# Subject matrices gathered raw and multiplied in 32x32 tiles, GpSimd left with gathers only, MLP weights loaded slice by slice, and unread products in the first four attention tiles

## The edit

- A gather per tile (`subject`) fetches each sequence's raw L0 and L1 matrices. VectorE adds the identity to L1, TensorE multiplies the two in 32x32 tiles along the diagonal of a PSUM bank that was zeroed once, and ScalarE copies the block diagonal out. `select` and `blocks` are gone; `mix` has three PSUM banks.
- GpSimd computes nothing: rotary tables and all eight weight rests go to VectorE, `V1M` to ScalarE. It issues 16 subject gathers ahead of the cache gathers.
- The MLP weights lie slice by slice (gate, up, down and adapters of one 128-wide slice together), their load begins after the broadcast of the block rows, and TensorE waits for each slice's rest on its own in the first MLP; four rests are made while that MLP runs.
- Four rotated-query buffers in place of two: queries of tiles 2 and 3 are rotated before attention begins.
- `fill(n)` issues n bf16 matmuls of 512 columns whose product nobody reads, 51 in all, between the steps of the first four tiles.
- The block rows are transposed on TensorE before their round trip through HBM, and two index steps move one pair later.

```diff
+            def subject(n):
+                g.indirect_dma_start(WSEL[:, n, :], None, layers, bass.IndirectOffsetOnAxis(SIDX[:, n:n + 1], 0)).then_inc(s_wsel[n // 2], 16)
-            def select(i):                      # GpSimd
-            def rope_tables(tc, ts, a, done):   # GpSimd; now the same on VectorE
-            def rest_piece(i):                  # GpSimd
-            def part_v(k):                      # GpSimd
+            pool.wait_ge(s_sidx, 1)
+            subject(0)
+            subject(1)
+            window_blocks()
+            for n in range(2, NQ):
+                subject(n)
             pool.wait_ge(s_oidx, 1)
-            old(0)
-            select(2)
-            old(1)
-            select(3)
-            rope_tables(TCQ, TSQ, 0, s_tcq)
-            old(2)
-            old(3)
-            for i in range(NPIECE // 2):
-                rest_piece(i)
+            for k in range(SQ):
+                old(k)
...
+            def matrices(p):                    # ScalarE
+                act.wait_ge(s_mp, p + 1)
+                wait(act, s_x2p, 2 * p - 4)
+                a.activation(BD[p % 3][:].rearrange("p t c -> p (t c)"), PS[:, MATS[p % 2], 0:2 * P], ACT.Copy).then_inc(s_bd, 1)
+            def last_values(k):                 # ScalarE
+                wait(act, s_av, k)
+                for b in range(QB):
+                    m = a.activation(V1M[:, b, :], KV1[k % SQ][:, P:KV], ACT.Copy, scale=cc(C_BLK + b))
+                m.then_inc(s_vm, 1)
...
-            def blocks(p):                      # VectorE
+            def second_layers(p):               # VectorE
+                dve.wait_ge(s_wsel[p], 32)
+                w1 = WSEL[:, 2 * p:2 * p + 2, T:2 * T]
+                v.tensor_tensor(w1, w1, cc(C_I32, T).unsqueeze(1).broadcast_to([P, 2, T]), ALU.add).then_inc(s_w1i, 1)
...
             rope_q(1)
-            for p in range(3, NPAIR):
+            q_sum(3)
+            rope_q(2)
+            q_sum(4)
+            rope_q(3)
+            for p in range(5, NPAIR):
                 q_sum(p)
-                if p > 3:
-                    rest_piece(p)
             q_inverse(SQ, NQ, 2)
+            rest_piece(0)
+            rest_piece(1)
...
+            def matrices(p):                    # TensorE
+                pe.wait_ge(s_w1i, p + 1)
+                wait(pe, s_bd, p - 1)
+                for n in (2 * p, 2 * p + 1):
+                    for first in (True, False):
+                        for b in range(QB):
+                            rows = slice(T * b, T * b + T)
+                            left = WSEL[rows, n, 0:T] if first else C[rows, C_I32:C_I32 + T]
+                            m = mm(PS[rows, MATS[p % 2], P * (n % 2) + T * b:P * (n % 2) + T * b + T], left, WSEL[rows, n, T:2 * T], start=first, stop=not first)
+                m.then_inc(s_mp, 1)
...
+            def fill(n):
+                for _ in range(n):
+                    mm(PS[:, 1, :], consts16[:, 0:P], consts16[:, 0:4 * P], start=True, stop=True)
...
+            fill(4)
             keys_t(0)
+            fill(4)
             scores(0)
             keys_t(1)
+            fill(3)
             scores(1)
+            fill(6)
             probs_t(0)
+            fill(3)
             weigh_v(0)
...
-            pe.wait_ge(s_wrd, NPIECE // 2)
-            pe.wait_ge(s_wrp, NPIECE // 2)
```

More of the change, by code:

```diff
@@ L39, with piece @@
 BIG = 280000.0
[L42 to L47, removed]
+W_AG, W_AU, W_F = 0, 2 * P, 4 * P
+F_G, F_U, F_BG, F_BU, F_D, F_AD = 0, 2 * P, 4 * P, 5 * P, 6 * P, 8 * P
+FCOLS = 9 * P
+W_BD = W_F + NF * FCOLS
 WCOLS = W_BD + D
-NPIECE = 8
-PIECE = WCOLS // NPIECE
+def piece(f):
+    return slice(0 if f == 0 else W_F + FCOLS * f, WCOLS if f == NF - 1 else W_F + FCOLS * (f + 1))
 C_ID = 0
@@ L60 @@
 C_SGN = C_INV + HALF
-C_ONE = C_SGN + HD
-C_S32 = C_ONE + P
+C_S32 = C_SGN + HD
 C_N16 = C_S32 + 2
@@ L132, in two_pi_parts, with build @@
     return float(c1), float(c2), float(c3)
-def build(nc, x, small, ints, wqkv, wo, wmlp, kvpool, windows, consts, later, window, pick, out, knew, valid, blocks_of):
+def build(nc, x, small, ints, wqkv, wo, wmlp, kvpool, windows, consts, later, window, pick, layers, out, knew, valid, blocks_of):
     ctx = ExitStack()
@@ L180, in build @@
         X = sb("X", [P, NQ, D])
-        SEL = [sb(f"SEL_{i}", [P, 2, NQ, T]) for i in range(2)]
+        WSEL = sb("WSEL", [P, NQ, 2 * T])
         TCK = sb("TCK", [P, NQ, 2, HALF])
         TSK = sb("TSK", [P, NQ, 2, HALF])
-        first_end = at[0] = max(at[0], shared + 28 * 1024 + 1024)
+        first_end = at[0] = max(at[0], shared + 27 * 1024)
         WQKV = sb("WQKV", [P, 2, 4 * P])
@@ L201, in build @@
         OH = sb("OH", [2 * T, NQ], F32R)
-        BD = [sb(f"BD_{i}", [P, 2, QB, T]) for i in range(3)]
+        BD = [sb(f"BD_{i}", [P, 2, P]) for i in range(3)]
         SQK = [sb(f"SQK_{i}", [P, 2 * G, HD]) for i in range(2)]
@@ L228, in build @@
         BWA = sb("BWA", [P, 2])
+        TWT = sb("TWT", [TWN + WSLOT, B])
         BWU = sb("BWU", [P, 1])
@@ L243, in build @@
         OWL = sb("OWL", [B, TWN * BLOCK], place=late - 4128)
-        NONE_ = sb("NONE", [P, B + NQ], place=sqq_at)
+        NONE_ = sb("NONE", [P, B + NQ])
         at[0] = shared
-        QR = [sb(f"QR_{i}", [P, H, HD]) for i in range(2)]
+        QR = [sb(f"QR_{i}", [P, H, HD]) for i in range(SQ)]
         QA = sb("QA", [P, H, HD])
@@ L260, in build @@
         OT = sb("OT", [P, 2, QB, T])
-        V1M = [sb(f"V1M_{i}", [P, QB, P]) for i in range(2)]
+        V1M = sb("V1M", [P, QB, P])
         first_end = max(first_end, at[0])
@@ L286, in build @@
         s_xl = [sem(f"s_xl{i}") for i in range(SQ)]
-        s_raw = [sem(f"s_raw{i}") for i in range(NPIECE)]
+        s_raw = [sem(f"s_raw{i}") for i in range(NF)]
         s_row = [sem("s_row0"), sem("s_row1")]
@@ L290, in build @@
             "s_set", "s_idx", "s_widx", "s_tw", "s_arg", "s_trg", "s_tck", "s_tcq"))
[L291 to L294, removed]
+        s_w1, s_cjp, s_sidx, s_cj, s_zero, s_w1i, s_mp, s_vm = (sem(n) for n in (
+            "s_w1", "s_cjp", "s_sidx", "s_cj", "s_zero", "s_w1i", "s_mp", "s_vm"))
+        s_bd, s_x2p, s_xt, s_kvp, s_vc, s_sqk, s_ssk, s_rtk, s_rot, s_rs, s_kn = (sem(n) for n in (
+            "s_bd", "s_x2p", "s_xt", "s_kvp", "s_vc", "s_sqk", "s_ssk", "s_rtk", "s_rot", "s_rs", "s_kn"))
+        s_twp, s_twt = sem("s_twp"), sem("s_twt")
+        s_wsel = [sem(f"s_wsel{i}") for i in range(NPAIR)]
         s_kst = [sem(f"s_kst{i}") for i in range(3)]
@@ L299, in build @@
             "s_qp", "s_qc", "s_sqq", "s_ssq", "s_rtq", "s_riq", "s_qr"))
-        s_wh, s_wrd, s_wrp = sem("s_wh"), sem("s_wrd"), sem("s_wrp")
+        s_wh, s_wr = sem("s_wh"), sem("s_wr")
         s_old = [sem(f"s_old{i}") for i in range(SQ)]
         s_new = [sem(f"s_new{i}") for i in range(SQ)]
-        s_kt, s_kts, s_sc, s_sc3, s_mx, s_ex, s_ri, s_pr, s_ptp, s_pta, s_ptd = (sem(n) for n in (
-            "s_kt", "s_kts", "s_sc", "s_sc3", "s_mx", "s_ex", "s_ri", "s_pr", "s_ptp", "s_pta", "s_ptd"))
-        s_vm, s_av, s_ot, s_wo, s_x3 = (sem(n) for n in ("s_vm", "s_av", "s_ot", "s_wo", "s_x3"))
+        s_kt, s_kts, s_sc, s_sc3, s_mx, s_ex, s_ri, s_pr, s_ptp, s_pta, s_ptb, s_ptd = (sem(n) for n in (
+            "s_kt", "s_kts", "s_sc", "s_sc3", "s_mx", "s_ex", "s_ri", "s_pr", "s_ptp", "s_pta", "s_ptb", "s_ptd"))
+        s_av, s_ot, s_wo, s_x3 = (sem(n) for n in ("s_av", "s_ot", "s_wo", "s_x3"))
         s_xh, s_xr = sem("s_xh"), sem("s_xr")
@@ L332, in unit @@
             return (ring_at(k) + gp, KEYS * b) if b < 3 else (ring_at(k) + 2, KEYS * gp)
+        MIX = (0, 1, 4)
+        MATS = (5, 6)
         block = ctx.enter_context(nc.Block())
@@ L343, in _ @@
                     sp.dma_start(WQKV[:], wqkv).then_inc(s_wqkv, 16)
-                if i == 1:
+                if i == 3:
                     sp.dma_start(LATER[:].rearrange("p a i w -> p (a i w)"), later).then_inc(s_later, 16)
-            for i in range(NPIECE):
-                cols = slice(PIECE * i, PIECE * i + PIECE)
+            sp.wait_ge(s_kvm, 1)
+            sp.dma_start(valid, KVM[:]).then_inc(s_kvd, 16)
+            sp.wait_ge(s_brow, 16)
+            for i in range(NF):
+                cols = piece(i)
                 sp.dma_start(WRAW[:, cols], wmlp[:, cols]).then_inc(s_raw[i], 16)
-                if i == 0:
-                    sp.wait_ge(s_kvm, 1)
-                    sp.dma_start(valid, KVM[:]).then_inc(s_kvd, 16)
                 if i == 1:
@@ L389, in _, with window_blocks @@
             g = nc.gpsimd
-            pool.wait_ge(s_widx, 1)
-            g.indirect_dma_start(TWI[:], None, windows, bass.IndirectOffsetOnAxis(WIDX[:], 0)).then_inc(s_tw, 16)
-            def select(i):
[L395 to L398, removed]
-            def rope_tables(tc, ts, a, done):
[L402 to L405, removed]
+            def window_blocks():
+                pool.wait_ge(s_widx, 1)
```

(181 more changed lines are left out.)

110 lines of the change are left out of this document (37 added, 73 removed).

## The program it belongs to

```python
w = L0_weights[subj]                                  # (64, 32, 32), 8 subjects
x = x + einsum('bct,bcd->bdt', x, w) + bias[subj][:, :, None]
x = x + einsum('bct,bcd->bdt', x, L1_weights[subj])
q, k, v = x @ Wq.T, x @ Wk.T, x @ Wv.T                # 8 query heads, 4 key heads, 32 wide
q, k = rope(rms(q), pos), rope(rms(k), pos)           # pos = kv_lens + 0..31
k_blocks, v_blocks = scatter(k, v at block_table[pos // 16], pos % 16)
p = softmax(q @ gathered_k.T * scale, last 128 keys only)
x = x + (p @ gathered_v) @ Wo.T
h = silu(lora(x, Wg, Ag, Bg)) * lora(x, Wu, Au, Bu)   # 256 -> 1024
x = x + lora(h, Wd, Ad, Bd)                           # 1024 -> 256
```

## The kernel as it stood

| | us |
|---|---|
| three runs | 472.11, 466.54, 465.56 (median 466.54) |
| profiled execution: its own time, span | 469.13, 467.3 |
| TensorE busy | 407.8 (87%) |
| VectorE busy | 265.2 (57%) |
| GpSimd busy | 188.5 (40%) |
| ScalarE busy | 175.9 (38%) |
| mean granted TensorE clock | 0.94 |

### Profiler output for the unedited kernel

One profiled execution on the slowest core, in us unless ns is written; L12 is line 12 of the kernel. 1 busy time (PEld: TensorE's weight loads), 2 busy tenths in 40 slices (PEclk: granted clock), 3 DMA queues, 4 the chain that ended last, 5 costly groups with the idle time before them and its releaser, 6 DMA issues.

```text
span 467.3 us, 8264 instructions
## 1 busy us (share of the span) xinstructions
PE 407.8 (87%) x3258; PEld 322.4 (69%) x3258; DVE 265.2 (57%) x521; ACT 175.9 (38%) x503; POOL 188.5 (40%) x176
## 2 busy tenths in 40 slices
PE   2799958846768899999899999989999996999994
PEld 2687746735656677777687777768877775778872
DVE  5839984869863564564663555567456434333332
ACT  2134334754421544434552434436244443221221
POOL 3288820886677753735446264635500000000000
PEclk9998768977976999999999999999999999799999
DMA  8396212111122112112031101203000000000001
GB/s 290 86 369 230 58 64 71 24 26 35 51 67 65 46 37 58 46 27 66 13 105 29 37 21 50 66 7 108 10 11 2 1 2 0 20 26 1 0 0 45
DMA packets 16129, 26.55 MB, mean 57 GB/s; under 512 B 5012, under 2 KB 11372, under 8 KB 16092
## 3 DMA queue, kind: packets, MB, share of 16 engines
q0 software_dynamic: 6944, 12.44, 9.6%
q1 hardware_dynamic: 8780, 12.86, 7.9%
q10 hardware_dynamic: 368, 0.73, 0.5%
HBM read 28.26 MB, written 4.22 MB: 69 GB/s over the span
## 4 chain that ended last, share of the span: by engine, by line
PE 69%; DVE 22%; issue 4%; ACT 3%; DMA 1%; DVEq 0%
PE PS L1312 15%; PE PS L1314 14%; PE PS L1313 14%; PE PS L1134 7%; PE PS L1305 3%; PE PS L1258 3%; DVE PEXP L960 3%; PE PS L1181 2%; PE PS L1296 2%; DVE KVN L816 2%; PE PS L1298 2%; PE PS L1249 1%; PE PS L1168 1%; PE PS L1193 1%; DVE PR L961 1%
## 5 line engine op out<-in xcount | busy, mean ns | idle before, releaser
L419 POOL DMA_INDIRECT KV<-k_new,NIDX x64 | 67.6, 1056 | 43.4 <-DMA k_new<-KVN 20.1
L411 POOL DMA_INDIRECT KV<-in_kvpool,OIDX x64 | 63.2, 987 | 22.2 <-issue 18.7
L1312 PE MATMUL PS<-XH,WH 128*128 128x512 f32 x144 | 61.3, 426 | 2.2 <-DVE XR L980 1.5
L999 DVE SCALAR_TENSOR_TENSOR GA<-TH,PS 128x512 f32<-128x512 f32 x32 | 22.0, 688 | 68.3 <-ACT TH L582 68.3
L1313 PE MATMUL PS<-XR,WH 128*128 128x512 f32 x144 | 58.4, 406 | 0.0
L1314 PE MATMUL PS<-XH,WR 128*128 128x512 f32 x144 | 58.3, 405 | 0.0
L552 ACT ACTIVATE PEXP<-PS,NMX 128x160 f32<-128x160 f32 x128 | 48.6, 400 | 24.8 <-DVE NMX L949 24.8
L432 POOL TENSOR_TENSOR V1M<-KV,C 128x512 f32<-128x512 f32 x16 | 17.4, 1089 | 81.6 <-PE PS L1298 81.5
L1312 PE MATMUL PS<-HH,WH 128*128 128x512 f32 x96 | 39.6, 412 | 3.7 <-DVE HR L1012 3.6
L582 ACT ACTIVATE TH<-PS 128x512 f32<-128x512 f32 x32 | 19.2, 599 | 62.6 <-PE PS L1314 62.6
L588 ACT ACTIVATE HH<-HF 128x512 fp32r<-128x512 f32 x32 | 20.3, 633 | 57.9 <-DVE HF L1006 57.9
(11 more groups left out here) (193 smaller groups left out, 823.2 us busy)
## 6 DMA issues: line engine op xcount, KB each, us to landing
WRAW<-in_wmlp SPq DMA_DIRECT2D x8, 624.0 KB, 10.8
X<-in_x SPq DMA_DIRECT2D x4, 512.0 KB, 7.1
k_new<-KVN SPq DMA_DIRECT2D x8, 256.0 KB, 2.1
out<-QT SPq DMA_DIRECT2D x8, 256.0 KB, 2.4
KV<-k_new,NIDX POOLq DMA_INDIRECT x80, 2.6
KV<-in_kvpool,OIDX POOLq DMA_INDIRECT x64, 2.8
WQKV<-in_wqkv SPq DMA_DIRECT2D x1, 512.0 KB, 5.6
BROW<-blocks_of ACTq DMA_DIRECT2D x1, 448.0 KB, 6.0
```

The source lines that it names most:

```text
L411: g.indirect_dma_start(KV0[k % SQ][:, j, :], None, kvpool, bass.IndirectOffsetOnAxis(OIDX[:, QB * k + j:QB * k + j + 1], 0)).then_inc(s_ol ...
L419: g.indirect_dma_start(KV0[k % SQ][:, j, :], None, knew, bass.IndirectOffsetOnAxis(NIDX[:, QB * k + j:QB * k + j + 1], 0), bounds_check=NT ...
L999: v.scalar_tensor_tensor(GA[:], TH[:], 1.0, PS[:, 0, :], ALU.add, ALU.mult).then_inc(s_ga, 1)
L1312: mm(o, wh, high, start=start, stop=False)
```

## Expected

From 142 us on TensorE was taken to bound the kernel; the front and four attention tiles could move. Terms 14 - 2 + 2 + 4 gave 18 to 20 us less: 447 us, 435 to 457 in 8 cases of 10.

## On the chip

The kernel now needs 3.1% less time.

The median fell from 466.17 us (465.56 to 472.11, four runs) to 452.86 us (451.52 to 454.18, four runs), by 13.3 us; the ratio is 0.969, with an interval of 0.962 to 0.976.

What follows compares the result with a forecast made beforehand.

Steps and rivals of the forecast that it cites:

- the forecast's sum of 18: Whole kernel: front 14, MLP loss 2, query rotation 2 net and unread matmuls 4, giving 18 to 20 us less.
- the one long step: Front: a 0.42 us scaling of keys took 8.64 us during three GpSimd weight rests; 8.2 us to be had.
- the front's sum of 14 us: Front: 8.2 us from the stretched key scaling, 4 from shorter such stretches, 2 from the one-hot product leaving the chain.
- the rotation of queries 2 and 3: Attention tiles: rotating these queries ahead of the stage saves 4 us, of which 2 come back before the first tile.
- the unread products: First four attention tiles: 51 matmuls take 13 to 26 us, mostly in waits for VectorE, and save 4 us.
- The way to a slower end: Unread matmuls at the low clock, 26 us, mostly before ready work, and subject gathers holding back the front: about 478 us.
- the 2 us forecast as lost in the first MLP: Behind the queries or inside the first MLP: weight rests moved to VectorE compete with its work, 2 us back.

## Looking back

### Why the time fell, and by less than forecast

The forecast was 447 us with a range of 435 to 457; the kernel took 452.9, faster by 13.3 us where 18 to 20 were forecast. Its direction and range held, and three of its steps did not. In the two profiled executions the difference is 17.6 us, near the forecast's sum of 18, but that is luck, as errors cancel: it is 9.3 us in the front, 6.0 in the queries and the attention stage and 2.3 in the MLP, where 14, 6 and a loss of 2 were forecast.

The main cause of the gain is that GpSimd no longer computes while VectorE works through the front. In the trace of before, a scaling of keys on VectorE started at 48.86 us, 0.02 us after GpSimd began three weight rests, and took 8.64 us where the same instruction takes 0.42 us elsewhere; a small step beside the fourth rest took 2.83 us in place of 0.32. Moving just these four rests to VectorE, in the kernel as it was before, brought both steps down to 0.42 and 0.32 us, the queries began 10.4 us earlier (66.4 us for 76.8), and the kernel took 462.0 us for 469.7 on the same chip (ratio 0.989, with an interval to 0.997), since the attention stage behind grew by 2.9 us with the work moved into it. The forecast put 12 us on this, 8.2 of them on the one long step; that step of it was right in its mechanism and close in size.

The Trainium skill, "SBUF — State Buffer", says in its section "Who interferes with whom" that a VectorE instruction with two SBUF inputs contends with a GpSimd instruction that reads SBUF, and in "Summary: rules for kernel authors" that the second one to issue is fully blocked until the first finishes. The trace agrees in kind: both stretched steps have two SBUF inputs, both start after GpSimd's, and they end 0.2 to 0.3 us behind it. It shows more in extent: the 8.64 us lasted through three GpSimd instructions in a row (8.36 us), not one of 2.8 us.

The first step that failed is the front's sum of 14 us: it was 9.3. The forecast did not look at where the later weight load would land. The change starts the load at 28 us, behind the broadcast of the block rows, so it stands ahead of the first key store on the same queue. That store, issued at 36.1 us, took 15.7 us, the median of the eight being 2.6; ScalarE waited 10.1 us for it, because the three key buffers were all in use, and TensorE and VectorE then ran out of work (VectorE's longest wait for ScalarE there was 8.9 us). With the load started at 19 us instead, the queries began at 62.4 us in place of 67.5 and the kernel took 447.6 us; with the stores issued from GpSimd's queue and the load left late, 63.5 us and 447.9 us. So about 5 us of the forecast gain was given back there; with the earlier load the front is 14.4 us shorter than before, the 14 that were forecast. Taken apart, the front's 9.3 us are 10.4 for the rests, about 4 for the rest of the new front (66.4 against 62.4 us), and 5.1 given back; this assumes that the parts add up.

The Trainium skill, "DMA: Bandwidth & Descriptors", section "Queues, rings and completion order", says that each DMA engine takes the descriptors of one ring in order and goes round between the queues that have work. The runs agree: on GpSimd's queue, which carries gathers but not the load, the slowest store took 7.8 us in place of 15.7 under the same load, and not 2.6, as one would expect while the engines are still shared.

The second step that failed is the rotation of queries 2 and 3, forecast to save 4 us in the attention stage and to cost 2 ahead of it. Moved back into the stage, it left the stage at 38.7 us (38.4 with it ahead) and shortened the stretch ahead by 1.2 us. It saves next to nothing in this kernel; that the unread products hide it is likely and was not tried. The stretch from queries to scores stayed at 21.5 us: on the chain that ended last three rests (4.1 us) left it, and the two rotations (1.3 and 1.6 us) and two weight conversions on ScalarE (1.1 and 1.3 us) came in.

The forecast priced this step by a row that says something else: it read 1.64 us on that chain as a rotation's first step and the wait before it. But the step itself was long, in the trace of before:
```profile
104.53 1.72 DVE L909 TENSOR_TENSOR QA<-QT,TCQ 128x256 f32<-128x256 f32 x1
...
104.90 1.05 POOL L432 TENSOR_TENSOR V1M<-KV,C 128x512 f32<-128x512 f32 x1
...
112.28 0.42 DVE L909 TENSOR_TENSOR QA<-QT,TCQ 128x256 f32<-128x256 f32 x1
...
114.48 1.81 POOL L432 TENSOR_TENSOR V1M<-KV,C 128x512 f32<-128x512 f32 x1 [2.09 <-PE PS L1298]
...
115.31 1.26 DVE L961 TENSOR_TENSOR PR<-PEXP,RINV 128x256 f32<-128x256 f32 x1
```
In the next tile the same step took 0.42 us. The long one, and a scaling of probabilities at 115.31 us that takes 0.42 us elsewhere, ended 0.3 us after GpSimd had made masked values (`V1M`): 2.1 us of delay in the same pattern as in the front. (By these rows the first of them began 0.4 us before GpSimd's, so that the second is the one held up is not borne out there.) The change gives the masked values to ScalarE, and in its trace the first step of the sixteen rotations takes 0.42 us on average, where it took 0.82.

The unread products did what was forecast, 4 us; without them the attention stage took 42.1 us at a granted clock of 0.74, with them 38.4 us at 1.00. Their price is on the low side of the forecast's 13 to 26 us: six in a row took 1.47 us, so 51 take some 12.5 us, an estimate; as the stage became shorter, most of that must have fallen into waits. The way to a slower end, that they would run at the low clock in front of ready work, did not come about, since the clock rose with them. Without them the stage was still 2.5 us shorter than before. The likeliest reason is the 2.1 us just told, gone with the masked values' move from GpSimd to ScalarE; but no run undid that move alone, and copies moved from VectorE to ScalarE as well. VectorE's work in the stage fell from 33.4 to 27.4 us, of which the two rotations are 2.8.

The third step that failed is the 2 us forecast as lost in the first MLP, where the moved rests compete with its work. The MLP part became 2.3 us shorter (322.2 for 324.5 us). In the trace of before its first 5 us ran at a granted clock of 0.50, in that of after at 1.00, and 5 us at half speed are 2.5 us of work. Six rests run from the start of this part on (127.3 to 190.1 us; the description of the change has four), and they cost nothing that can be seen. That the unread products buy the shorter part is not shown: without them the first 2.5 us ran at 0.50 again, yet the part took 322.0 us, with the clock at 1.00 later on, over 40 us where the kernel after had 0.91; and with the rests alone moved, and no unread products, it began at 1.00 and took 321.7 us. One trace of each kernel does not separate these causes.

### What to carry to other kernels

Look for VectorE instructions that take many times what their kind takes elsewhere and see what GpSimd does in the same microseconds; moving that arithmetic can be worth more than its own length. When a large load is moved later, list the small transfers that will be issued behind it on its queue and how many buffers they hold up: here one 256 KB store behind a load of some 5 MB cost 5 us. Work taken out of a stage may gain next to nothing (here 2.8 us of VectorE's work and 0.2 us of the stage), so undo such a step alone before counting on it. And before a long step on the chain is read as a wait, compare it with the same step elsewhere.

### What was not expected of the hardware

One VectorE instruction was held through three GpSimd instructions in a row (8.64 us against 8.36), and another, of 0.43 us elsewhere, took 2.62 us beside two in a row (it began at 36.51 us, they ran from 36.33 to 38.84), so here a run of them counted whole. Gathers that GpSimd issued did not do this: a scaling of keys took its 0.42 us at 45.69 us in the trace of before, inside a gather's row (45.38 us, 0.94 us long). TensorE's granted clock stayed at 1.00 over an attention stage of 38 us once unread products stood in its gaps, where it averaged 0.74 without them; TensorE was busy for 33.5 of 38.4 us with them, and for 32.1 of 42.1 without.
